# Routed expert tiles: scatters two in flight, split waits, and late weight parts one per tile

**Trace summary.** The page is one execution under the profiler, slowest core; times in us unless marked ns, Lnnn a source line. Parts: engine busy times, 40 slices in busy tenths (PEclk is TensorE's granted clock), DMA queues, the critical chain, the costliest instruction groups (busy, mean ns, idle before and its releaser), DMA issues. The chain is left out here.

```text
span 1255.1 us, 23346 instructions
## 1 busy us (share of the span) xinstructions
PE 1206.3 (96%) x8574; PEld 910.4 (73%) x8574; DVE 799.3 (64%) x1682; ACT 689.4 (55%) x954; POOL 360.5 (29%) x282
## 2 busy tenths in 40 slices
PE   7889999999999999999999999999999997999996
PEld 7767777777777777777777777766556875888885
DVE  4666676777767776767777676777855532444443
ACT  5446666666666666666666666656675221222221
POOL 2112232322332332223233233311212551223332
PEclk8989999999999999999999999999999998999999
DMA  4695656778768666777776666666344939633332
GB/s 149 207 242 162 193 162 178 198 215 219 209 200 242 185 183 206 207 203 222 210 210 193 197 178 173 174 186 154 89 133 170 380 118 360 212 56 53 55 52 38
DMA packets 162284, 224.94 MB, mean 179 GB/s; under 512 B 65583, under 2 KB 132023, under 8 KB 162174
## 3 DMA queue, kind: packets, MB, share of 16 engines
q1 hardware_dynamic: 147998, 191.12, 53.5%
q0 software_dynamic: 9216, 16.46, 6.1%
q10 hardware_dynamic: 4960, 15.86, 3.5%
HBM read 128.40 MB, written 93.58 MB: 177 GB/s over the span
## 5 line engine op out<-in xcount | busy, mean ns | idle before, releaser
L805 DVE TENSOR_REDUCE mx<-side 128x1 f32<-128x402 f32 (+2 forms) x1004 | 524.3, 568 | 138.7 <-PE side L524 127.0
L631 ACT ACTIVATE prob<-st 128x1024 f32<-128x1024 f32 (+1 forms) x416 | 412.9, 1022 | 183.9 <-PE st L548 182.1
L524 PE MATMUL side<-kst,qst 96*128 96x402 f32 (+2 forms) x1004 | 321.3, 379 | 3.6 <-DVE mx L805 2.6
L548 PE MATMUL st<-qst,kst 97*128 97x512 f32 (+1 forms) x832 | 265.4, 401 | 4.4 <-issue 3.7
L524 PEld LDWEIGHTS side<-kst,qst 96*128 96x128 f32 x1004 | 183.6, 188 | 113.2 <-issue 42.0
L562 PE MATMUL acc<-prob,v 128*32 128x256 f32 (+1 forms) x3328 | 208.1, 383 | 0.0
L548 PEld LDWEIGHTS st<-qst,kst 97*128 97x128 f32 (+1 forms) x832 | 148.6, 186 | 13.5 <-issue 5.3
L562 PEld LDWEIGHTS acc<-prob,v 128*32 128x32 f32 (+1 forms) x3328 | 94.1, 109 | 80.3 <-issue 23.6
L838 POOL TENSOR_TENSOR clo<-raw,chi 128x768 fp32r<-128x768 f32 (+1 forms) x32 | 60.9, 1903 | 318.2 <-ACT chi L667 318.2
L1739 POOL DMA_INDIRECT out<-yg,rows_of x39 | 60.8, 1558 | 162.6 <-DMA out<-yg,rows_of 105.7
L844 POOL TENSOR_TENSOR flo<-fc,fhi 128x768 fp32r<-128x768 f32 (+1 forms) x26 | 49.9, 1920 | 180.0 <-ACT fhi L683 180.0
(11 more groups left out here) (257 smaller groups left out, 1711.6 us busy)
## 6 DMA issues: line engine op xcount, KB each, us to landing
kst<-parts_at SPq DMA_DIRECT2D x90, 400.2 KB, 6.0
parts_at<-parts SPq DMA_DIRECT2D x48, 384.0 KB, 6.7
wall<-w_at ACTq DMA_DIRECT2D x10, 1536.0 KB, 9.7
w_at<-piece_hi SPq DMA_DIRECT2D x27, 512.0 KB, 6.7
w_at<-piece SPq DMA_DIRECT2D x27, 512.0 KB, 5.9
v<-v_at SPq DMA_DIRECT2D x32, 408.0 KB
raw<-ctx_t SPq DMA_DIRECT2D x24, 384.0 KB, 6.2
piece<-gate_up SPq DMA_DIRECT2D x18, 512.0 KB, 5.4
```

The costliest lines, as they stand in the source:

```text
L524: pe.matmul(side[u.bank][:, 0:w], t.qst[0:96, pair, col * P:(col + 1) * P], t.kst[0:96, pair, o:o + w], start=True, stop=True).then_inc(si ...
L548: mm = pe.matmul(into[0:rows, i * 2 * NQ:(i + 1) * 2 * NQ], t.kst[0:97, GP * g + i, s * P:s * P + rows], t.qst[0:97, GP * g + i, :], start ...
L631: act.activation(prob[0:rows, s, :], st[(KT * g + s) % 2][0:rows, :], ACT.Exp, scale=float(DH) ** -0.5).then_inc(exp_done, 1)
L805: dve.tensor_reduce(mx[:, p % 2, hq, r:r + 1], side[u.bank][:, 0:ranges_of(p)[r][1]], AX.X, ALU.max)\
```

**Timings so far.**

| what | value |
|---|---|
| time, median of 3 runs | 1258.71 us (1258.66 to 1260.78) |
| the profiled execution: its own time | 1256.93 us |
| the profiled execution: its span | 1255.1 us |
| granted TensorE clock, mean of the span | 0.987 |
| busy: TensorE matmul / VectorE / ScalarE / GpSimd | 96% / 64% / 55% / 29% |
| stretch of the routed tiles, 1040 to 1080 us: TensorE busy, clock, DMA share | 32.24 of 40 us, 0.91, 1.01 |
| the same, 1120 to 1160 us | 40.00 of 40 us, 1.00, 0.33 |
| ScalarE's wait for the stores of y, once | 10.3 us |

**Computes.**

```python
def _L0_xattn_ref(ref_feat, sup_feat, W_fc, b_fc, W_q, b_q, W_k, b_k, W_v, b_v):   # FEAT 256, G 16, DG 16
    sup = jax.nn.relu(sup_feat @ W_fc.T + b_fc)
    ref = jax.nn.relu(ref_feat @ W_fc.T + b_fc)
    q = (ref @ W_q.T + b_q).reshape(bs, N1, G, DG)
    k = (sup @ W_k.T + b_k).reshape(bs, -1, G, DG)
    aff = jnp.einsum('bqhd,bkhd->bhqk', q, k) * (1.0 / np.sqrt(DG))
    p = jax.nn.softmax(aff, axis=-1)
    out_h = jnp.einsum('bhqk,bkf->bhqf', p, sup)
    Wv = W_v.reshape(G, DG, FEAT)
    attn = jnp.einsum('bhqf,hjf->bqhj', out_h, Wv).reshape(bs, N1, FEAT) + b_v
    return ref + attn

def _L0_ffn_ref(x, gate_w, base_gate_up, base_down, expert_gate_up, expert_down):
    H, I, E, K = (256, 512, 8, 2)
    base_y = _silu_mul(x @ base_gate_up) @ base_down        # silu(first half) * second half
    xf = x.reshape(-1, h)                                   # 2048 tokens x 256
    probs = jax.nn.softmax((xf @ gate_w).astype(jnp.float32), axis=-1)
    w, idx = jax.lax.top_k(probs, K)
    w = (w / w.sum(axis=-1, keepdims=True)).astype(x.dtype)
    comb = jnp.zeros((n, n_exp), x.dtype).at[jnp.arange(n)[:, None], idx].add(w)
    out = jnp.zeros_like(xf)
    for e in range(n_exp):
        y = _silu_mul(xf @ expert_gate_up[e]) @ expert_down[e]
        out = out + comb[:, e:e + 1] * y
    return out.reshape(b, s, h) + base_y

# x (8, 256, 256), ctx_2048 (8, 1601, 256), all float32
x = x + _L0_xattn_ref(_layernorm(x, axis=-1), ctx_2048, ...)
x = x + _L0_ffn_ref(_layernorm(x, axis=-1), ...)
```

**Change tried.** Late parts: none is issued before tile 0; the ten go out one per tile in tiles 1 to 10, and the wait for `rows_out` and `y_out` stands in tile 4 instead of tile 0. Order: TensorE does the transposes of `hg` of the tile before inside the gate half and those of the next tile's rows inside the up half, after two matmuls of each; it waits for `xgl` and `hgl` only where these terms begin; ScalarE does the high part of `hg` ahead of the Silu. Scatters: two semaphores take turns, so that scatter n waits for scatter n-2 and, where tile n begins a new expert or lies behind the last expert's end, also for n-1; VectorE computes the value of that wait for every tile (`landed`), GpSimd loads it into a register, and the first three scatters run one at a time.

```diff
--- before.py
+++ after.py
...
 
 FIRST_LATE = [(7, 0), (7, 1), (6, 0)]
 THEN_LATE = [(e, a) for e in (3, 4, 5, 6) for a in range(2) if (e, a) not in FIRST_LATE]
+LATE_PARTS = FIRST_LATE + THEN_LATE
+LATE_AT = 1
 
 
 SLOT_TILES = (TOP * N + E * (P - 1)) // P
 XG = 4
 YG = 5
+FREE = 3
 ROW = D + 2
 
 
...
             ranking = lend("ranking", [P, 4, KC * P])
             hf = [lend(f"hf{i}", [P, TW]) for i in range(2)]
         ends = ranking[0:1, 0:2, :].rearrange("p i n -> p (i n)")[:, 0:SLOT_TILES * E].rearrange("p (n e) -> p n e", e=E)
+        behind_ends = ranking[0:1, 0:2, :].rearrange("p i n -> p (i n)")[:, SLOT_TILES * E:]
+        landed_f = behind_ends[:, 0:SLOT_TILES]
+        halves = behind_ends[:, SLOT_TILES:SLOT_TILES + 2 * (SLOT_TILES // 2 + 1)].rearrange("p (a b) -> p a b", b=2)
         below, ones = [ranking[:, 2 + i, 0:P] for i in range(2)]
 
         wall = sb("wall", [P, E * W2], F32R)
...
         expert = sb("expert", [1, SLOT_TILES], I32)
         need_f = sb("need_f", [1, SLOT_TILES])
         need = sb("need", [1, SLOT_TILES], I32)
+        landed = sb("landed", [1, SLOT_TILES], I32)
         slot_f = sb("slot_f", [P, T, TOP])
         slots = sb("slots", [P, T, TOP], U32)
         weight = sb("weight", [P, T, TOP])
...
         yg_full = sem("yg_full")
         yg_done = sem("yg_done")
         yg_row = sem("yg_row")
-        yg_out = sem("yg_out")
+        yg_out = [sem(f"yg_out{i}") for i in range(2)]
 
         def after(eng, s, value):
             if value > 0:
                 eng.wait_ge(s, value)
+
+        def scattered(eng, n):
+
+            if n >= 0:
+                eng.wait_ge(yg_out[n % 2], 16 * (n // 2 + 1))
 
         def place(e):
 
...
                     load_rows(n)
 
                 sp.wait_ge(y_out, 16 * TC)
-                sp.wait_ge(yg_out, 16 * SLOT_TILES)
+                for n in range(SLOT_TILES - 2, SLOT_TILES):
+                    scattered(sp, n)
 
             @block.gpsimd
             def _(pool):
...
                 pool.iota(iota_s[:, :], [[1, SLOT_TILES]], base=0, channel_multiplier=0,
                           allow_small_or_imprecise_dtypes=True).then_inc(consts, 1)
                 pool.iota(goal[:, :], [[P, T]], base=0, channel_multiplier=1).then_inc(consts, 1)
+                pool.iota(halves[:, :, :], [[1, SLOT_TILES // 2 + 1], [0, 2]], base=0, channel_multiplier=0,
+                          allow_small_or_imprecise_dtypes=True).then_inc(consts, 1)
                 for f in range(POOL_N):
                     shared_product(pool, 0, f)
                     if f > 0:
...
 
 
                 pool.wait_ge(y_out, 16 * TC)
+                def landed_before(n):
+                    return pool.value_load(landed[0:1, n:n + 1], min_val=16 * ((n - 1) // 2),
+                                           max_val=16 * ((n - 1) // 2 + 1))
+
+                pool.wait_ge(expert_done, 2)
+                behind = None
                 for n in range(SLOT_TILES):
                     pool.wait_ge(yg_done, n + 1)
                     pool.wait_ge(yg_row, n + 1)
-                    after(pool, yg_out, 16 * n)
+                    scattered(pool, n - 2)
+                    if n < FREE:
+                        scattered(pool, n - 1)
+                    else:
+                        pool.wait_ge(yg_out[(n - 1) % 2], behind)
                     pool.indirect_dma_start(
                         out=out,
                         out_offset=bass.IndirectOffsetOnAxis(ap=rows_of[:, n:n + 1], axis=0),
-                        in_=yg[:, n % YG, :], in_offset=None, compute_op=ALU.add).then_inc(yg_out, 16)
+                        in_=yg[:, n % YG, :], in_offset=None, compute_op=ALU.add).then_inc(yg_out[n % 2], 16)
+                    if FREE <= n + 1 < SLOT_TILES:
+                        behind = landed_before(n + 1)
 
             @block.vector
             def _(dve):
...
                     link(dve.tensor_scalar(need_f[:, :], expert_f[:, :], EARLY - 0.5, 32.0 * (E - EARLY), ALU.is_ge,
                                            ALU.mult))
                     dve.tensor_scalar(need[:, :], need_f[:, :], 1.0, None, ALU.add).then_inc(late_in, 1)
+                    link(dve.tensor_tensor(landed_f[:, 1:], expert_f[:, 1:], expert_f[:, :-1], ALU.is_gt))
+                    link(dve.scalar_tensor_tensor(landed_f[:, 1:], in0=expert_f[:, 1:], scalar=E - 0.5,
+                                                  in1=landed_f[:, 1:], op0=ALU.is_gt, op1=ALU.max))
                     link(dve.tensor_scalar(expert_f[:, :], expert_f[:, :], -1.0, float(E - 1), ALU.mult, ALU.add))
                     dve.tensor_scalar(expert[:, :], expert_f[:, :], 0.0, None, ALU.max).then_inc(expert_done, 1)
+                    dve.wait_ge(consts, 8)
+                    link(dve.tensor_tensor(landed_f[:, 1:], landed_f[:, 1:],
+                                           halves.rearrange("p a b -> p (a b)")[:, 0:SLOT_TILES - 1], ALU.add))
+                    dve.tensor_scalar(landed[:, 1:], landed_f[:, 1:], 16.0, None, ALU.mult).then_inc(expert_done, 1)
 
                 def low_x(n):
                     dve.wait_ge(xgh_done, n + 1)
...
 
                     dve.wait_ge(yg_full, n + 1)
                     dve.tensor_copy(rows_of[:, n:n + 1], xg[:, n % XG, D + 1:D + 2].bitcast(U32)).then_inc(yg_row, 1)
-                    after(dve, yg_out, 16 * (n - YG + 1))
+                    scattered(dve, n - YG)
                     dve.tensor_scalar(yg[:, n % YG, :], py[1][:, 0:D], xg[:, n % XG, D:D + 1], None, ALU.mult)\
                        .then_inc(yg_done, 1)
 
...
                     shared_high(c, FT - 1)
                 turn_x(0)
 
-
-
-                for e, a in FIRST_LATE:
-                    load_part(act, place(e), w_at, e, a, late_in)
-
                 def turn_h(n):
                     act.wait_ge(hg_turned, n + 1)
                     after(act, yg_full, n)
...
                        .then_inc(hgh_done, 1)
 
                 for n in range(SLOT_TILES):
+                    if n > 0:
+                        turn_h(n - 1)
                     act.wait_ge(gate_full, n + 1)
                     after(act, hg_done, n)
                     act.activation(sg[:, :], pg[n % 2][:, :], ACT.Silu).then_inc(sg_done, 1)
-                    if n > 0:
-                        turn_h(n - 1)
                     if n + 1 < SLOT_TILES:
                         turn_x(n + 1)
 
-                    if n == 0:
+                    if n == LATE_AT + len(FIRST_LATE):
                         for rows_half in rows_out:
                             act.wait_ge(rows_half, 8 * TOP * T)
                         act.wait_ge(y_out, 16 * TC)
-                    if n < len(THEN_LATE):
-                        e, a = THEN_LATE[n]
+                    if 0 <= n - LATE_AT < len(LATE_PARTS):
+                        e, a = LATE_PARTS[n - LATE_AT]
                         load_part(act, place(e), w_at, e, a, late_in)
                 turn_h(SLOT_TILES - 1)
 
...
                     last_results(TQ - 1, range(FT)).then_inc(y_full, 1)
 
                 def turn_x(n):
+
                     pe.wait_ge(xg_in[n % XG], 16 * (n // XG + 1))
                     after(pe, xgl_done, n)
                     for ck in range(KC):
...
                 def needed(n):
                     return pe.value_load(need[0:1, n:n + 1], min_val=1, max_val=1 + 32 * (E - EARLY))
 
-                def up_half(n, w, dst, o, full, load):
+                def up_half(n, w, dst, o, full, load, between):
+
                     i, loaded = 0, None
                     for a, part in ((xgh, 0), (xgh, WE), (xgl, 0)):
+                        if o == 0 and a is xgl:
+                            pe.wait_ge(xgl_done, n + 1)
                         for ck in range(KC):
                             mm = pe.matmul(dst[:, :], a[n % 2][:, ck, :],
                                            wall[:, bass.ds(w * W2 + part + ck * 2 * I + o, I)],
                                            start=(i == 0), stop=(i == 3 * KC - 1))
                             i += 1
+                            if i == 2 and between is not None:
+                                between()
                             if i == 3 and load is not None:
                                 loaded = load(n + 1)
                     mm.then_inc(full, 1)
                     return loaded
 
                 def down_half(n, w):
-                    pe.wait_ge(hgl_done, n + 1)
+                    pe.wait_ge(hgh_done, n + 1)
                     after(pe, yg_done, n)
                     i = 0
                     for a, part in ((hgh, 0), (hgh, WE), (hgl, 0)):
+                        if a is hgl:
+                            pe.wait_ge(hgl_done, n + 1)
                         for f in range(FT):
                             mm = pe.matmul(py[1][:, 0:D], a[:, f, :],
                                            wall[:, bass.ds(w * W2 + part + WD + f * D, D)],
...
```

(14 more changed lines are left out.)

**Estimate beforehand.** The prediction took TensorE to set the pace, except for a pause at the start. Savings of 9.9 us (ScalarE's wait), 0.7 (earlier transposes), 0 (tiles 2 to 37) and 0.2 (end) summed to -10.8 us: 1247.9 us, range 1244.0 to 1251.5.

**Effect.** The edit saved 1.6% of the run time.

The changed kernel takes 1239.6 us (median of 4 runs, 1236.66 to 1240.63) against 1258.68 us; the ratio is 0.9841, 95% interval 0.9819 to 0.9864: 19.1 us less. The profiled execution of the changed kernel took 1240.63 us itself, the slowest of its four, and its span is 1238.8 us; the profiled spans lie 16.3 us apart. All executions reported here ran in the fast state, so medians and ratios can be compared as they stand; a ratio is taken from executions side by side and can differ by 0.001 from the quotient of the medians beside it.

The account below looks back on a forecast made before the run.

Parts of the forecast that it names:

- TensorE sets the pace: Routed tiles: TensorE is never without work, 5.10 us a tile, and VectorE, ScalarE and the scatters keep up, except at the start.
- moving ScalarE's wait: Start of routed tiles: moving the 10.32 us wait for stores of y from tile 0 to tile 4 saves 9.9 us.
- the earlier transposes: Before tile 1: transposing its rows earlier takes most of a 1.02 us wait, 0.7 us saved.
- split waits and new order: Tiles 2 to 37: they give slack only to engines that aren't waited for, counted as 0.
- late parts cost a stall: Near tile 12: stall of some 4 us only if experts 0 to 2 fill 11 tiles or fewer, one chance in ten.
- the end gives 0.2 us: Last tiles: down product about 0.7 us earlier, but scatters stay one at a time if tiles hold no tokens; 0.2 counted.
- The strongest way to slower: TensorE, 38 tiles: inside transposes and two added waits open 0.35 us gaps a tile, 13.3 us, ending at 1261; slower 0.04.

**Why the prediction was wrong, and where it was right.**

The main cause of the outcome: in the kernel before, two paths ended almost together. The last tile's result was ready at 1247.8 us, and the last of 39 scatters, one behind the other, went out at 1249.2. The change shortened the tiles' path by 18.7 us and let the scatters overlap, so that they could follow. The results of tiles 1 to 36 had lain ready 1.2 to 13.6 us before their scatters went; after the change it was under 1 us from tile 12 on, but for the last. With everything changed but the scatters the last result was ready at 1229.4 us and the kernel still took 0.9975 of the time before; with the scatters let loose too it took 0.9841, 19.1 us less by the medians. Of the 18.7 us of the tiles' path the profiled spans show 16.3, since tile 0 began 1.9 us later after the change and the last scatter followed the last result by 2.0 us instead of 1.35. With the new schedule of the late parts alone, and scatters that write instead of adding, 2.4 us to their landing instead of 3.8, the kernel took 0.9918: a shorter chain frees the time without two in flight.

- That TensorE sets the pace and VectorE, ScalarE and the scatters keep up: this step failed. The tiles did run undisturbed, since five result buffers hide a lag of the scatters from TensorE (13.6 us before, up to 22.3 us with everything changed but the scatters), but the end did not depend on TensorE alone. The page before had it: GpSimd waited 105.7 us, in 29 of 39 cases, for the scatter before. That read as harmless, being a wait of an engine only 29% busy. But a chain of DMA landings keeps no engine busy: 1.56 us on GpSimd and about 3 us of waiting make 4.4 to 5.0 us for most scatters, against tiles of 5.17 us, and a scatter beside the late parts up to 10.2 us, so the chain, set back at the start, had only just caught up with the tiles when they ended.
- That moving ScalarE's wait gives 9.9 us and the earlier transposes 0.7: right as a mechanism and in size. From the first gate half to the fourth 11.0 us went, 9.1 of them with the late parts' schedule alone. It was wrong as a gain by itself, as the sum took it: with that schedule alone the kernel took 0.9997 of the time before (0.9977 to 1.0017), because the first scatter went 7.1 us earlier but the 38 steps behind it took 6.0 us longer beside the parts.
- That split waits and new order give slack only to engines that aren't waited for, 0 for tiles 2 to 37: this is the term that put the time outside the range of 1244.0 to 1251.5 us. A tile fell from 5.17 to 4.87 us, 10.5 us over 35 tiles. In the timeline before, the low part of the activation ended at 1107.37 us and the down product began at 1107.51; the 0.17 us of idle time in front of its weight load bore the name "issue" and no releaser, and a TensorE shown busy for 40.00 of 40 us seemed to have nothing to give. With the wait alone split, tiles took 4.87 us; with whole waits and the transposes moved forward, they took 4.87 us too. So the cost was the wait for the low part at the head of the down product: it goes when the wait moves behind the matmuls that don't need it, and also when the low part is there 1.0 us before. How much of the 0.3 us was the wait itself and how much the following eight matmuls being spaced wider (1.09 against 0.94 us in the changed kernel) was not separated.
- That late parts cost a stall only if experts 0 to 2 fill 11 tiles or fewer: no wait for the weights appears in the trace; the last part was issued at 1087.62 us, about where it was forecast. What was not in the sum is a loss of about 3.9 us in four tiles while the parts load, the two longest behind rows of the next tile. With the transposes back between the halves, where the rows are needed later, the long tiles of that stretch cost 0.8 us; with five row buffers besides, nothing, and the kernel took 0.9814 of the time before. That the rows also landed later than before is not shown: their median landing was 7.2 us against 5.5 in 1040 to 1100 us, but 5.3 against 6.9 in 1040 to 1080.
- That the end gives 0.2 us, if the last tiles hold no tokens: from the last gate half to the last result 1.2 us went, but the last scatter still waited for the one before (2.99 us after, 2.97 before), and left 2.0 us after the last result instead of 1.35. That leaves 0.6 us where 0.2 was counted.
- The strongest way to slower, gaps of 0.35 us a tile from transposes inside a half, didn't happen: with the transposes inside and whole waits a tile took 4.87 us, with split waits and the transposes between the halves 4.88.

The sum as it should have stood: start -11.0, tiles -10.5, stalls +3.9, end -1.2 for the tiles' path, -18.8, on the condition that the scatters no longer chain. The forecast of 1247.9 us had the first term and missed the second, and it missed the condition, which the change happened to meet.

**What to carry to other kernels.**

A chain of DMAs that wait for each other is a path of its own, though its engine is idle most of the time: add up its steps from where it starts, those beside other traffic too, and compare where it ends with where the pacing engine ends, before valuing anything on that engine. Here 38 steps took 195.7 us; 38 quiet ones of 4.6 us would be 175, and that estimate would have hidden the chain. When two paths end within a per cent, judge the parts of a change together, since single parts show little: the late parts' schedule alone gave 0.9997 of the time before, the overlapping scatters alone 0.9987, and both together 0.9909. And an engine shown fully busy by pipelined records can still be released late once in every tile; compare the end of each input with the start of what reads it.

**What the runs showed of the hardware.**

- An indirect DMA that adds to DRAM landed 3.8 us after its issue, the same one without the add after 2.4 (medians, late in the span), and it cost GpSimd 1.56 us instead of 0.96. In the changed kernel, beside a weight load of 1.5 MB each tile (1040 to 1090 us), the median landing of an adding one was 8.8 us and that of rows of 129 KB 7.2; from 1100 to 1200 us, without such loads, it was 3.8 and 2.1.
- By the program, two adding scatters are in flight only where their rows can't meet. The Trainium skill, "DMA: Bandwidth & Descriptors", section "Rules for kernel authors", says that an accumulating DMA reads its destination and writes it later, so that another's write in between is lost; no run here tried to let them meet.
- In the kernel before, TensorE's granted clock was low during its pause of 7.8 us and the matmuls right behind it (0.68 in 1049 to 1055 us) and back at 1.00, the higher of its two levels, in 1055 to 1060; the mean of 1040 to 1080 us was 0.91. In the changed kernel, which has no such pause, it was 1.00 from 1040 to 1160 us.
